# Layer-0 attention: keys outside a query's chunk of 512 enter as sums over 153 products of key entries

## The edit

In the rows with chunks to their left, the full units of those chunks are replaced by two feature units. (q'.k')^2 over 17 entries is a sum over 153 pairs: a product of key entries times the square of a sum of two query entries (for equal indices, the square of one entry). TensorE forms the query sums by a matrix of zeros and ones (em), 128 in unit M and the other 25, padded to 32, in unit R; ScalarE squares them; TensorE multiplies by st, the sums of key products times values (and times 1) over all chunks to the left. These sums are made three times in a group: TensorE copies out key entries (K, by the matrix ku), ScalarE moves them to kc, VectorE multiplies them into phi, TensorE multiplies by the values with a column of ones (Z), VectorE adds to sa, GpSimd copies to st. There are 176 units: 128 on the diagonal, 24 M and 24 R. Rows of a group alternate between its pairs. The sums over the weights, on VectorE before too, become steps of their own (A) in groups 1 and 2, with three DMA slots in place of four.

```diff
+A0_DIM = 17
+A0_MAIN = 128
+A0_FEAT = 160
...
+    rows = [(2 * g + x, c) for g in range(4) for c in range(4) for x in range(2)]
     units, batches = [], []
-    for p in range(8):
-        for c in range(4):
-            js = list(range(4 * c + 4))
-            for b in range(0, len(js), 2):
-                batches.append((p, c, [len(units) + x for x in range(2)], b + 2 == len(js)))
-                units += [(p, c, js[b]), (p, c, js[b + 1])]
+    for r, (p, c) in enumerate(rows):
+        kinds = (["M", "R"] if c > 0 else []) + list(range(4 * c, 4 * c + 4))
+        for b in range(0, len(kinds), 2):
+            batches.append((r, [len(units) + x for x in range(2)], b + 2 == len(kinds)))
+            units += [(r, kinds[b]), (r, kinds[b + 1])]
+    first = [("W", ti, n2, 0) for ti in range(NT) for n2 in range(2)]
+    def spread(g, between):
+        got = []
+        for c in range(3):
+            got += [("K", g, c, 0), ("K", g, c, 1)] + between[2 * c:2 * c + 2] + [("Z", g, c)]
+        return got + between[6:]
+    fills = []
+    for g in range(3):
+        halves = [("P", g + 1, i, x) for i in range(A0_PIECES) for x in range(2)]
+        if g == 0:
+            halves = spread(0, halves)
+        if g > 0:
+            halves = [("Z", g, 2)] + halves
+        if g < 2:
+            tail = spread(g + 1, halves[-6:])
+            fills.append(halves[:-6] + tail[:-5] + tail[-3:-1] + tail[-5:-3])
+        else:
+            fills.append(halves + spread(3, [first.pop(0) for _ in range(9)]))
+    fills.append(first)
...
+            left = sum(3 if b[2] else 2 for b in batches[k:22 * g + 22])
+            n = -(-len(fills[g]) * (3 if last else 2) // left)
+            if g < 2 and kk == 20:
+                n = len(fills[g]) - 2
+        else:
+            n = 5 if kk < 4 else len(fills[3])
+        for _ in range(min(n, len(fills[g]))):
+            out.append(fills[g].pop(0))
+        while g in (1, 2) and sums < min(64, -(-(k - 21) * 64 // 43)):
+            out.append(("A", sums))
+            sums += 1
...
+        phi = place(nc, p + "phi", 88, [128, A0_FEAT, 16], BF16)
+        kc = place(nc, p + "kc", 93, [128, 42, 4, 4], BF16)
+        st = [place(nc, p + f"st{g}", kb, [128, 3, 2, 5, 64], BF16) for g, kb in enumerate((80, 84, 32, 8))]
...
+                g.memset(vv[:, :, :, :, 64:65].rearrange("p a b c d -> p (a b c) d"), 1.0)
+                g.memset(phi[:, 153:160, :], 0.0)
...
+                for q in range(4):
+                    if q == 3:
+                        for x in range(2):
+                            g.wait_ge(s_pj, A0_PIECES * (3 + x))
+                            g.dma_start(wo[x][:, :, :], wo_d[:, 4 * x:4 * x + 4, :]).then_inc(s_wo[x], 16)
+                    for c in range(3):
+                        g.wait_ge(s_ze, 3 * q + c + 1)
+                        g.tensor_copy(st[q][:, c, 0, :, :], sa[:, :, 0:64])
+                        g.tensor_copy(st[q][:, c, 1, :, :],
+                                      sa[:, :, 64:65].broadcast_to([128, 5, 64])).then_inc(s_st, 1)
...
-                    if i >= 4:
-                        sp.wait_ge(s_ws, i - 3)
-                    sp.dma_start(wst[:, i % 4, :],
-                                 w_d[i // 32][:, 1024 * (i % 32):1024 * (i % 32 + 1)]).then_inc(l_w[i % 4], 16)
+                    if i >= 3:
+                        sp.wait_ge(s_ws, i - 2)
+                    sp.dma_start(wst[:, i % 3, :],
+                                 w_d[i // 32][:, 1024 * (i % 32):1024 * (i % 32 + 1)]).then_inc(l_w[i % 3], 16)
...
+                    elif it[0] == "K":
+                        _, g, c, x = it
+                        n = bank[it]
+                        bank_free(t, n)
+                        if it == ("K", 0, 0, 0):
+                            t.wait_ge(cstm, 32)
+                        t.wait_ge(s_pe, A0_PIECES * g + 4 * c + 2)
+                        for y in range(2):
+                            tt = 4 * c + 2 * x + y
+                            mm = t.matmul(pj[:, n % 2, 168 * y:168 * (y + 1)],
+                                          kT[:, g % 2, 128 * tt:128 * (tt + 1)], ku[:, :],
+                                          start=True, stop=True)
+                        mm.then_inc(s_kp, 1)
+                    elif it[0] == "Z":
+                        _, g, c = it
+                        n = bank[it]
+                        bank_free(t, n)
+                        t.wait_ge(s_ft, 3 * g + c + 1)
+                        t.wait_ge(s_pe, A0_PIECES * g + 4 * c + 4)
+                        for h in range(4):
+                            for y in range(4):
+                                t.matmul(pj[:, n % 2, 65 * h:65 * (h + 1)], phi[:, 0:A0_MAIN, 4 * y + h],
+                                         vv[:, g % 2, 4 * c + y, h, :], start=(y == 0), stop=(y == 3))
+                        for y in range(4):
+                            for h in range(4):
+                                mm = t.matmul(pj[32 * h:32 * (h + 1), n % 2, 260:325],
+                                              phi[:, A0_MAIN:A0_FEAT, 4 * y + h],
+                                              vv[:, g % 2, 4 * c + y, h, :], start=(y == 0), stop=(y == 3))
+                        mm.then_inc(s_zp, 1)
...
+                            q = qT[a:a + 32, pr // 2 % 2, 512 * c + n0:512 * (c + 1)]
+                            if j == "M":
+                                mm = t.matmul(sS[:, u % 2, h, :], em[a:a + 32, 0:A0_MAIN], q,
+                                              start=True, stop=True, tile_position=(a, 0))
+                            elif j == "R":
+                                mm = t.matmul(sS[a:a + 32, u % 2, 0, :], em[a:a + 32, A0_MAIN:A0_FEAT], q,
+                                              start=True, stop=True, tile_position=(a, a))
+                            else:
+                                mm = t.matmul(sS[:, u % 2, h, n0:512],
+                                              kT[a:a + 32, pr // 2 % 2, 128 * j:128 * (j + 1)], q,
+                                              start=True, stop=True, tile_position=(a, 0))
                         mm.then_inc(s_S, 1)
...
+                        g, lead = pr // 2, u == n_row[r][0]
                         if u in diag:
                             t.wait_ge(s_mk, diag[u] + 1)
                         else:
                             t.wait_ge(s_sq, u + 1)
...
+                        if lead and c > 0:
+                            t.wait_ge(s_st, 3 * g + c)
+                        if lead and r >= 1:
+                            t.wait_ge(s_y, r)
+                        for x in range(2):
+                            to = (yy, dn)[x]
+                            for h in range(2):
+                                hh = 2 * (pr % 2) + h
+                                if j == "M":
+                                    mm = t.matmul(to[64 * h:64 * (h + 1), :], st[g][:, c - 1, x, hh, :],
+                                                  bq[:, u % 4, h, :], start=lead, stop=False)
+                                elif j == "R":
+                                    a = 32 * hh
+                                    mm = t.matmul(to[64 * h:64 * (h + 1), :], st[g][a:a + 32, c - 1, x, 4, :],
+                                                  bq[a:a + 32, u % 4, 0, :], start=False, stop=False,
+                                                  tile_position=(a, 64 * h))
+                                else:
+                                    n0 = 128 * (j - 4 * c)
+                                    val = vv[:, g % 2, j, hh, 0:64] if x == 0 else ones[:, :]
+                                    mm = t.matmul(to[64 * h:64 * (h + 1), n0:512], val,
+                                                  bq[:, u % 4, h, n0:512], start=lead, stop=False)
                         mm.then_inc(s_av, 1)
...
                     elif it[0] == "S":
                         u = it[1]
...
+                        if j == "R":
+                            a = 64 * (pr % 2)
+                            s.activation(bq[a:a + 64, u % 4, 0, :], sS[a:a + 64, u % 2, 0, :],
+                                         AF.Square).then_inc(s_sq, 1)
+                        else:
+                            n0 = 128 * (j - 4 * c) if u in diag else 0
+                            s.activation(bq[:, u % 4, :, n0:512], sS[:, u % 2, :, n0:512],
+                                         AF.Square).then_inc(s_sq, 1)
+                    elif it[0] == "K":
+                        _, g, c, x = it
+                        n = bank[it]
+                        s.wait_ge(s_kp, 6 * g + 2 * c + x + 1)
+                        if g + c > 0:
+                            s.wait_ge(s_ft, 3 * g + c)
+                        s.activation(kc[:, :, 2 * x:2 * x + 2, :].rearrange("p c t h -> p t c h"),
+                                     pj[:, n % 2, 0:336].rearrange("p (t c h) -> p t c h", t=2, c=42),
```

(119 more changed lines are left out.)

50 lines of the change are left out of this document (20 added, 30 removed).

## The program it belongs to

```python
def taylor_exp(x):                      # f(x) = [1, x / d^(1/4), vec(x x^T) / (sqrt(2) sqrt(d))]
    d = x.shape[-1]
    rd = jnp.sqrt(jnp.float32(d)); rrd = jnp.sqrt(rd); r2 = jnp.sqrt(jnp.float32(2.0))
    x2 = (x[..., :, None] * x[..., None, :]).reshape(*x.shape[:-1], d * d) / r2
    return jnp.concatenate([jnp.ones(x.shape[:-1] + (1,)), x / rrd, x2 / rd], axis=-1)

qf, kf = taylor_exp(q), taylor_exp(k)
A = jnp.tril(jnp.einsum('bhnf,bhmf->bhnm', qf, kf))
y = jnp.einsum('bhnm,bhme->bhne', A, v)
z = 1.0 / (jnp.einsum('bhlf,bhlf->bhl', qf, jnp.cumsum(kf, axis=2)) + EPS)
out = (y * z[..., None]).transpose(0, 2, 1, 3).reshape(b, l, 1024) @ Wo
x = x + out
```

## Where the time went without the edit

| | |
|---|---|
| time, median of 3 | 2172.13 us (2171.31 to 2175.96) |
| span of the profiled execution, slowest core | 2175.0 us |
| spans of the eight cores | 2152.5 to 2175.0 us |
| TensorE (PE) busy | 1921.3 us, 88% |
| VectorE (DVE) busy | 1181.2 us, 54% |
| ScalarE (ACT) busy | 1104.1 us, 51% |
| GpSimd (POOL) busy | 93.1 us, 4% |
| DMA | 170.14 MB, mean 78 GB/s |

### One profiled run, no edit

One profiled execution on the slowest core, in us unless ns is written; L12 is line 12 of the kernel. 1 busy time (PEld: TensorE's weight loads), 2 busy tenths in 40 slices (PEclk: granted clock), 3 DMA queues, 4 the chain that ended last, 5 costly groups with the idle time before them and its releaser, 6 DMA issues. The chain is left out here.

```text
span 2175.0 us, 35508 instructions; the slowest of 8 cores (2152.5 to 2175.0 us)
## 1 busy us (share of the span) xinstructions
PE 1921.3 (88%) x12314; PEld 893.3 (41%) x12314; DVE 1181.2 (54%) x2093; ACT 1104.1 (51%) x2053; POOL 93.1 (4%) x151
## 2 busy tenths in 40 slices
PE   4899999997799999999987787777688899979999
PEld 3444333333344444444444444443434344434444
DVE  4324656455445523413636666666679588874442
ACT  5577777655411100111216766777767588863331
POOL 0000000000000000000000000000155000000000
PEclk9899999997899999999999988998799899989999
DMA  7203555200287705630001000100100422242331
GB/s 188 45 1 108 173 176 174 60 1 1 51 225 230 224 17 118 201 69 1 1 1 30 11 11 11 31 11 2 40 2 1 173 71 78 72 132 95 112 112 69
DMA packets 65180, 170.14 MB, mean 78 GB/s; under 512 B 4464, under 2 KB 37232, under 8 KB 57840
## 3 DMA queue, kind: packets, MB, share of 16 engines
q1 hardware_dynamic: 58496, 134.31, 18.7%
q0 software_dynamic: 6512, 33.56, 8.7%
HBM read 167.85 MB, written 33.55 MB: 93 GB/s over the span
## 5 line engine op out<-in xcount | busy, mean ns | idle before, releaser
L640 PE MATMUL f0R<-lnT,wgu 128*128 128x512 bf16 x1536 | 334.4, 381 | 1.7 <-PEq L218 1.7
L397 ACT ACTIVATE a0bq<-a0S 128x1024 bf16<-128x1024 f32 (+1 forms) x320 | 269.0, 893 | 123.0 <-PE a0S L317 122.1
L1368 PE MATMUL g1hp<-q1T,t 128*128 128x512 bf16 x1024 | 226.4, 382 | 7.0 <-DVE g1a L1491 5.5
L675 ACT ACTIVATE f0si<-f0R 128x1024 bf16<-128x1024 f32 x48 | 49.2, 1024 | 358.3 <-PE f0R L640 358.3
L1404 PE MATMUL g1hp<-g1t,q1T 128*128 128x512 fp8e4 x1024 | 224.2, 382 | 2.8 <-ACT q1T L1448 2.8
L640 PEld LDWEIGHTS f0R<-lnT,wgu 128*128 128x128 bf16 x1536 | 150.8, 98 | 184.4 <-issue 5.1
L1123 ACT ACTIVATE a1pt<-a1T 128x768 bf16<-128x768 bf16 (+2 forms) x152 | 118.0, 784 | 84.3 <-PE a1T L1003 77.2
L1368 PEld LDWEIGHTS g1hp<-q1T,t 128*128 128x128 fp8e4 x1024 | 98.7, 98 | 134.5 <-issue 22.3
L701 DVE TENSOR_TENSOR f0hT<-f0si,f0R 128x1024 bf16<-128x1024 bf16 x48 | 58.6, 1221 | 173.8 <-PE f0R L640 173.6
L1404 PEld LDWEIGHTS g1hp<-g1t,q1T 128*128 128x128 bf16 x1024 | 100.9, 99 | 125.4 <-issue 6.8
L934 PE MATMUL a1pj<-lnT,wqk 128*128 128x512 bf16 x512 | 145.7, 438 | 1.7 <-PEq L582 1.6
(11 more groups left out here) (193 smaller groups left out, 2970.5 us busy)
## 6 DMA issues: line engine op xcount, KB each, us to landing
a0wst<-g1w_d SPq DMA_DIRECT2D x64, 512.0 KB, 4.4
f0wst<-g1w_d SPq DMA_DIRECT2D x32, 1024.0 KB, 6.6
hs_scr<-g1hsp SPq DMA_DIRECT2D x32, 512.0 KB, 3.2
q1T<-hs_scr SPq DMA_DIRECT2D x7, 2048.0 KB, 9.1
wgu<-f0wgu_d POOLq DMA_DIRECT2D x24, 512.0 KB, 5.9
xs<-x SPq DMA_DIRECT2D x8, 1024.0 KB, 11.6
t_scr<-f0wt SPq DMA_DIRECT2D x32, 256.0 KB, 2.4
xo<-xs SPq DMA_DIRECT2D x16, 512.0 KB, 8.9
```

Of the source, the lines that this page charges most:

```text
L397: s.activation(bq[:, u % 4, :, n0:512], sS[:, u % 2, :, n0:512], AF.Square).then_inc(s_sq, 1)
L640: mm = t.matmul(R[:, k % 4, 512 * n2:512 * (n2 + 1)], wgu[:, cc % 3, x, j, :], lnT[:, j, t0 + 512 * n2:t0 + 512 * (n2 + 1)], start=(j == 0 ...
L1368: mm = t.matmul(hc[:, c % 2, 512 * n4:512 * (n4 + 1)], t1[:, c, j, :], q1T[:, j, 512 * n4:512 * (n4 + 1)], start=(j == 0), stop=(j == ND - 1))
```

## Measured

The edit saved 3.2% of the run time.

The changed kernel took 2102.5, 2105.0 and 2105.2 us, against 2171.3 to 2176.0 us before: ratio 0.9682 (95% interval 0.9664 to 0.9699), 69 us less (65 to 73). The profiled execution took 2105.2 us, span 2103.6 us.

The account below looks back on a forecast made before the run. Attention was taken as a loop through TensorE, ScalarE and VectorE with slack in each. Between net savings of 50 us (TensorE) and 135 us (ScalarE), nearer TensorE's, it expected 80 us less: 2,090 us, range 2,040 to 2,135.

Parts of the forecast that it names:

- the forecast's 0.64 us each: Attention stage: a full block of scores, values and sums needs about 0.64 us of TensorE, beside 0.98 us of ScalarE.
- TensorE's work falls by 50 us, ScalarE's by 135, and the saving lies between: Attention stage: net of work put back, TensorE loses about 50 us and ScalarE 135; the time saved should lie between.
- TensorE's put-back term: Attention stage, TensorE: 48 feature blocks 31 us, 384 narrow products 38 us at about 98 ns, 48 short products 5 us.
- The saving lies nearer TensorE's, since projections fill its gaps: Attention stage: the time saved should lie nearer TensorE's net 50 us than ScalarE's 135; 80 us less expected.
- two bounds: Attention stage: net work removed, about 50 us on TensorE and 135 us on ScalarE, between which 80 us was expected.
- VectorE gains about 45 us from the key products: VectorE: about 45 us more, from twelve feature products of 2,448 columns at some 3 us each, and small copies.
- The 64 weight sums stay on VectorE, fall into two shorter groups and delay the masks there: Two shorter head groups: the 64 sums, 76 us, leave VectorE nearly full there and delay the masks.
- In the last group the residual adds and norms stay: Last quarter of attention: residual adds and norm statistics share the loop, TensorE at 41.9 of 50 us; that work stays.
- The rival, 9 us lost at each of the 12 sums of key products: Key-product chain not hidden, VectorE in order holding up masks and projections: 108 us cost, 2,200 us; chance of slower 0.09.

## Looking back

### Why the prediction was right, and where its reasoning was not

The change made the kernel 69 us faster, 2,172 to about 2,105 us (0.9682, interval 0.9664 to 0.9699). The forecast was 80 us less, 2,090 us, with a range of 2,040 to 2,135: direction and range held, and the size was 11 us too large.

The main cause is that the blocks left out relieve two engines at once: ScalarE of their Squares (139 us less busy on the page) and TensorE of their products (some 66 us, an estimate: 144 blocks fewer at the forecast's 0.64 us each, less 19.5 and 6.8 us, the matmul rows of the work on the key products). With 144 Squares (148 us of ScalarE) put back in front of the real ones the kernel lost 58 of the 69 us (0.9947, 0.9913 to 0.998), and with them (152 us) at each batch's end 61 (0.9965, 0.9943 to 0.9987). With 48.5 us of TensorE products put back it lost 31 (0.9824), by an interval (0.9687 to 0.996) that allows almost nothing to 60; the median core of a die narrows this to 33 (2125 us against 2092), against 60 and 69 for the Squares, with no overlap between the dies compared (2123 to 2128 us, and 2142 to 2165). So what was put back on ScalarE cost more, though TensorE got back only about three quarters of its relief and ScalarE a little more than all.

The losses come to more than 69, because either engine alone can hold the loop. Read the other way round: with ScalarE's work back, so that only TensorE is relieved, the kernel is 8 to 12 us faster than before; with most of TensorE's work back it is 38 us faster; with both relieved, 69.

By head group, on the median of the eight cores (us; the first group from its first row's end to its last):

| | first | second | third | last |
|---|---|---|---|---|
| kernel before | 96.4 | 107.8 | 108.8 | 157.3 |
| changed kernel | 77.7 | 81.8 | 92.9 | 140.0 |
| with 37 us of Squares a group, in front | 91.9 | 95.2 | 100.5 | 169.4 |
| with 38 us of Squares a group, at the batch's end | 92.3 | 97.6 | 107.7 | 158.1 |
| with TensorE products: 13.6, 13.6, 17.0, 4.3 us | 89.8 | 95.8 | 101.8 | 143.3 |
| without the weight sums | 77.4 | 77.6 | 83.4 | 140.2 |

Point by point:

- *TensorE's work falls by 50 us, ScalarE's by 135, and the saving lies between.* It did, at 69. ScalarE's 139 us less on the page confirms its term. TensorE's put-back term was too large: 384 narrow products were reckoned at one weight load of 98 ns each, 38 us, and their matmul rows show 14.0 + 5.5 = 19.5 us busy. So TensorE's net was nearer 66 us, and the saving lies barely above it.
- *The saving lies nearer TensorE's, since projections fill its gaps.* This held in part. TensorE's restored products came back nearly in full in the first two groups (12 of 13.6 and 14 of 13.6 us) and for a half or more behind them. But the step priced ScalarE's time at little, and there it failed: ScalarE, busy 35.3 of 50 us before, was taken for an engine with slack. ScalarE's restored time cost 0.39 us a us (58 of 148) while its busy share stayed below 80%: it waits for scores in one batch and, working in order, holds up the next. In the first two groups some 37 us of it cost 13 to 16 us, in the last 18 to 29. The 80 us were chosen between two bounds and not added up; by the same reasoning with TensorE's 66 us the forecast would have come out higher and farther from 69, so that the number came this near is partly luck.
- *VectorE gains about 45 us from the key products.* The term was mis-sized: the long feature product took 1.28 us for 2,176 columns (0.59 ns a column), half the time a column of the sum that it was scaled from (1.21 us for 1,024, 1.18 ns). With the 272-column products (3.6 us in all) and twelve copies and adds of 0.49 us, VectorE gained 15.4 + 3.6 + 5.9 = 25 us; its busy time on the page rose by 21. The Trainium skill, "VectorE: DVE Perf Modes", section "The perf-mode tier table", puts a product of two 16-bit tensors in SBUF at two results a cycle and a reduction at one; the trace agrees.
- *The 64 weight sums stay on VectorE, fall into two shorter groups and delay the masks there.* Right for the third group above all, which is 9.5 us shorter without the sums; the second is 4.2 us shorter. Late masks were the smaller part: on the slowest core TensorE waited 4.3 us for one in the third group, and 8.8 us for rows' results. The sums of that group waited 10 us for their weights, once 6.4 us in a row, and that held a row's result, TensorE for 4.9 us, and then its products: eight products, 4,096 columns, took 3.46 us after the wait, at a granted clock of 0.54, and 1.90 before it, at 1.00, about the paces of the two clock levels, 1.2 and 2.4 GHz. The Trainium skill, "TensorE: Matmul & The Clock Gate", section "HAM oscillation — how this bites in real kernels", describes a clock that halves after waits for data; the trace agrees in that one place. On every core such waits end 10 to 14 us after a 1 MB load of the output projection's weights, and there are three slots now instead of four; which of the two makes the slots late was not tried. Since the sums also cost the kernel before about 11 us, the change lost only some 3 to 6 us to them.
- *In the last group the residual adds and norms stay.* Right: on the slowest cores it went from 157 to 142 us though ScalarE's busy time there fell by 36 us and TensorE's by 31. TensorE's granted clock in it fell from 0.87 to 0.80; with all feature work left out it still took 122 us.
- *The rival, 9 us lost at each of the 12 sums of key products.* It did not come: the first group, with five of them and no weight sums, fell from 105.0 to 86.9 us. Yet what was put back has its price: without all of it the kernel took 0.945 of the time before (0.941 to 0.949), 50 us less than the changed kernel, of which the first group gave 24. Leaving the blocks out alone, with part of the result not computed, saves 119 us; the change keeps 69.

What stays open is how the 58 and 61 us split between ScalarE's own order and the lower clock that TensorE had meanwhile (0.85 in the first group and 0.72 or 0.75 in the last with the Squares put back, 0.88 and 0.80 without). The new order of the rows, which alternate between a group's pairs, was not tried by itself.

### What to carry to other kernels

In a loop through three in-order engines, none of which is full, busy share does not tell whose work counts: put each engine's removed work back by itself and see what it costs, stage by stage. Here TensorE's relief alone was worth 8 to 12 us, ScalarE's alone 38 at most by the middle of the runs, both together 69. A change that shortens a stage also shortens the time that its background transfers have, so look at what else is paced inside it; here the third head group would have been 9.5 us shorter without the weight sums, whose slots came late. When stages are compared, compare the median of all cores: the slowest core alone put the price of TensorE's products in the second group at 9.5 us where the median says 14. Work that replaces other work is to be priced by itself: here it took back 50 of 119 us.

### What was not expected of the hardware

- TensorE's 384 products of 65 columns, each with a weight load of its own from addresses 32 bytes apart, took 19.5 us of busy time, 51 ns each, although one of the loads with 128 columns shows 166 ns where a load of dense weights shows 98 to 106. The 192 loads of 166 ns would be 31.9 us one after another and were busy for 13.4, so they overlap.
- ScalarE's Square of 1,024 columns took 1.03 us from PSUM and 1.06 us from a constant tile in SBUF, written as 8-bit floats, about as long as one written in bf16 (1.02 us).
